# Re-dividing the weight quantization among four stages, and giving its loads more slots

**Profiler page.** One profiled execution on the slowest core, in us unless ns is written; L12 is line 12 of the kernel. 1 busy time (PEld: TensorE's weight loads), 2 busy tenths in 40 slices (PEclk: granted clock), 3 DMA queues, 4 the chain that ended last, 5 costly groups with the idle time before them and its releaser, 6 DMA issues. The chain is left out here.

```text
span 1655.9 us, 15348 instructions; the slowest of 8 cores (1632.9 to 1655.9 us)
## 1 busy us (share of the span) xinstructions
PE 1251.1 (76%) x5440; PEld 537.0 (32%) x5440; DVE 418.9 (25%) x704; ACT 474.9 (29%) x550; POOL 84.7 (5%) x97
## 2 busy tenths in 40 slices
PE   0175189996696676661829779979997999979997
PEld 0021034442232232220303334434443444434443
DVE  1397335003323223232237220012000300031000
ACT  3145023334524434434402224002400241031400
POOL 4253100000000000000010000000000000000000
PEclk9988689998898888785868889999999999989999
DMA  9698752003535545545482155333533244231533
GB/s 186 148 168 143 109 95 52 1 0 118 139 100 184 143 154 156 148 161 147 126 163 40 29 163 179 113 108 104 170 120 110 77 134 146 102 127 32 160 123 119
DMA packets 137051, 198.62 MB, mean 120 GB/s; under 512 B 74096, under 2 KB 82320, under 8 KB 132624
## 3 DMA queue, kind: packets, MB, share of 16 engines
q1 hardware_dynamic: 109312, 142.63, 28.1%
q0 software_dynamic: 27664, 55.00, 17.0%
HBM read 199.76 MB, written 33.56 MB: 141 GB/s over the span
## 5 line engine op out<-in xcount | busy, mean ns | idle before, releaser
L1189 PE MATMUL pb<-bigA,wqA 128*128 128x512 bf16 x1024 | 226.2, 379 | 0.0
L1149 PE MATMUL pb<-xn,xbf 128*128 128x512 bf16 x1024 | 222.5, 380 | 0.0
L1132 PE MATMUL pb<-stm,bigB 128*128 128x512 bf16 x640 | 149.8, 397 | 58.4 <-DVE xa_bf L1005 37.4
L1171 PE MATMUL pb<-rt,projW 128*128 128x512 bf16 x512 | 128.3, 396 | 62.8 <-DVE rt L1010 46.8
L1090 ACT ACTIVATE bigA<-pb,biasL,sc 128x512 bf16<-128x512 f32 x128 | 99.5, 777 | 221.0 <-PE pb L1149 221.0
L1040 DVE SCALAR_TENSOR_TENSOR xf<-pb,biasL,xf 128x512 f32<-128x512 f32 x32 | 24.0, 751 | 479.5 <-PE pb L1189 479.5
L1149 PEld LDWEIGHTS pb<-xn,xbf 128*128 128x128 bf16 x1024 | 100.2, 98 | 121.7
L1189 PEld LDWEIGHTS pb<-bigA,wqA 128*128 128x128 bf16 x1024 | 100.2, 98 | 120.8
L1078 ACT ACTIVATE statsT<-xbf,sc 128x1024 bf16<-128x1024 f32 x64 | 79.4, 1240 | 182.4 <-DMA xbf<-W1T 96.7
L1119 PE MATMUL pb<-xn 128*128 128x512 bf16 x320 | 79.2, 415 | 49.1 <-PEq L924 28.1
L684 PE MATMUL pb<-projW,xn 128*128 128x512 bf16 x512 | 112.6, 382 | 0.0
(11 more groups left out here) (125 smaller groups left out, 943.6 us busy)
## 6 DMA issues: line engine op xcount, KB each, us to landing
xbf<-W1qS SPq DMA_DIRECT2D x128, 256.0 KB, 2.7
wqA<-W2qS SPq DMA_DIRECT2D x32, 1024.0 KB, 4.8
xbf<-W2T SPq DMA_DIRECT2D x32, 512.0 KB, 3.8
xbf<-W1T SPq DMA_DIRECT2D x32, 512.0 KB, 4.1
stm<-kern SPq DMA_DIRECT2D x8, 1024.0 KB, 9.3
bigA<-W2T POOLq DMA_DIRECT2D x32, 256.0 KB, 10.8
bigA<-W1T POOLq DMA_DIRECT2D x16, 512.0 KB, 10.8
xf<-xT SPq DMA_DIRECT2D x4, 2048.0 KB, 8.6
```

The lines of the kernel that those rows point to most:

```text
L1132: got = ti(t.matmul(bank[:, :], bigB[:, i * 1024 + ec * 128: i * 1024 + (ec + 1) * 128], stm[:, i * 512:(i + 1) * 512], start=(n == 0), st ...
L1149: got = ti(t.matmul(bank[:, :], xbf[:, (fc % 4) * 1024 + dc * 128: (fc % 4) * 1024 + (dc + 1) * 128], xn[:, p0:p0 + TS], start=(dc == 0), ...
L1171: got = ti(t.matmul(bank[:, :], projW[:, ec * 1024 + dc * 128: ec * 1024 + (dc + 1) * 128], rt[:, ec * 512:(ec + 1) * 512], start=first, s ...
L1189: got = ti(t.matmul(bank[:, :], wqA[:, (dc % 2) * 4096 + fc * 128: (dc % 2) * 4096 + (fc + 1) * 128], bigA[:, fc * 512:(fc + 1) * 512], st ...
```

**Old kernel.**

| what | us |
|---|---|
| median of 3 runs | 1655.04 |
| the profiled execution's own time | 1657.48 |
| its span, slowest of 8 cores | 1655.9 |

**Computes.**

```python
def _quantize(W):
    gamma = jnp.mean(jnp.abs(W))
    return jnp.clip(jnp.round(W / (gamma + EPS)), -1.0, 1.0)
Wq1 = _quantize(W1)          # W1: 4096 x 1024
Wq2 = _quantize(W2)          # W2: 1024 x 4096
h = jax.nn.relu(jnp.einsum('bsd,fd->bsf', x, Wq1) + b1)
out = jnp.einsum('bsf,df->bsd', h, Wq2) + b2
```

**Modification.** The four stages get 4, 8, 10 and 10 units (8, 16, 20 and 20 halves) in place of 8 units each. The load slots become 2, 3, 4 and 4: the third and fourth lie in the part of `stm` that belongs to key chunks below 4j, which the stage doesn't use. The order of the DMA queue's program is also new: the first loads, one for each slot, are issued at once; then, for each half, the queue waits for the half's addition, issues its store, waits for the store of the half before, and issues the load into that one's slot. The buffers between ScalarE and VectorE stay two.

```diff
         if layer == 0:
+            QUC = [4, 8, 10, 10]
+            u0 = sum(QUC[:j])
+            units_j = list(range(u0, u0 + QUC[j]))
+            NH = 2 * len(units_j)
+            NSL = [2, 3, 4, 4][j]
...
-                want = min(16, (16 * (a - 3)) // (NA - 7)) if a >= 4 else 0
+                want = min(NH, (NH * (a - 3)) // (NA - 7)) if a >= 4 else 0
...
+            stmF2 = stm.ap().bitcast(F32)
 
             def qldF(h):
-                return xbfF[:, (h % 2) * 1024:(h % 2) * 1024 + 1024]
+                s_ = h % NSL
+                if s_ < 2:
+                    return xbfF[:, s_ * 1024:s_ * 1024 + 1024]
+                return stmF2[:, (s_ - 2) * 1024:(s_ - 2) * 1024 + 1024]
 
             def qout(h):
-                return xbf[:, (h % 2) * 2048:(h % 2) * 2048 + 1024]
+                s_ = h % NSL
+                if s_ < 2:
+                    return xbf[:, s_ * 2048:s_ * 2048 + 1024]
+                return stm[:, (s_ - 2) * 2048:(s_ - 2) * 2048 + 1024]
...
-                    prev = QCARRY.get("qst")
-                    for h in range(16):
-                        if h >= 2:
-                            s.wait_ge(qst_q(h - 2)[1], q_qst[h - 2])
-                        elif j > 0:
-                            s.wait_ge(qst_q(14 + h)[1], prev[14 + h])
+                    if j > 0:
+                        for kq, tokq in QCARRY["fin"]:
+                            s.wait_ge(kq, tokq)
+                    for h in range(min(NSL, NH)):
                         q_qld[h] = qld_q(h)[0](s, qldF(h), q_src(h))
-                        if h >= 1:
-                            s.wait_ge(sV, cmb_tok[h - 1])
-                            q_qst[h - 1] = qst_q(h - 1)[0](s, q_dst(h - 1),
-                                                          qout(h - 1))
-                    s.wait_ge(sV, cmb_tok[15])
-                    q_qst[15] = qst_q(15)[0](s, q_dst(15), qout(15))
-                    QCARRY["qst"] = q_qst
+                    for h in range(NH):
+                        s.wait_ge(sV, cmb_tok[h])
+                        q_qst[h] = qst_q(h)[0](s, q_dst(h), qout(h))
+                        hl = h - 1 + NSL
+                        if h >= 1 and hl < NH:
+                            s.wait_ge(qst_q(h - 1)[1], q_qst[h - 1])
+                            q_qld[hl] = qld_q(hl)[0](s, qldF(hl), q_src(hl))
...
-                        u = 8 * j + h // 2
+                        u = units_j[h // 2]
```

More of the change, by code:

```diff
@@ L827, in attn_tile @@
                     qdone += 1
-            while qdone < 16:
+            while qdone < NH:
                 vplan.append(("q", qdone))
@@ L834, in attn_tile @@
             v_res = [0] * 8
-            cmb_tok = [0] * 16
+            cmb_tok = [0] * NH
             v_xa = 0
@@ L856, in attn_tile @@
             s_mask = [0] * NS
-            sg_tok = [0] * 16
+            sg_tok = [0] * NH
             for e in splan:
@@ L927, in attn_tile @@
             q_w2 = [0] * 8
-            q_qld = [0] * 16
-            q_qst = [0] * 16
+            q_qld = [0] * 64
+            q_qst = [0] * 64
             @blk.sync
@@ L936, in _ @@
                 if layer == 0:
-                    prev = QCARRY.get("qst")
-                    for h in range(16):
-                        if h >= 2:
-                            s.wait_ge(qst_q(h - 2)[1], q_qst[h - 2])
-                        elif j > 0:
-                            s.wait_ge(qst_q(14 + h)[1], prev[14 + h])
-                        q_qld[h] = qld_q(h)[0](s, qldF(h), q_src(h))
-                        if h >= 1:
-                            s.wait_ge(sV, cmb_tok[h - 1])
-                            q_qst[h - 1] = qst_q(h - 1)[0](s, q_dst(h - 1),
-                                                          qout(h - 1))
-                    s.wait_ge(sV, cmb_tok[15])
-                    q_qst[15] = qst_q(15)[0](s, q_dst(15), qout(15))
-                    QCARRY["qst"] = q_qst
+                    if j > 0:
+                        for kq, tokq in QCARRY["fin"]:
+                            s.wait_ge(kq, tokq)
+                    for h in range(min(NSL, NH)):
+                        q_qld[h] = qld_q(h)[0](s, qldF(h), q_src(h))
+                    for h in range(NH):
[5 more added lines that the diff above has]
+                            q_qld[hl] = qld_q(hl)[0](s, qldF(hl), q_src(hl))
+                    fin = {}
+                    for h in range(NH):
+                        fin[qst_q(h)[1].name] = (qst_q(h)[1], q_qst[h])
+                    QCARRY["fin"] = list(fin.values())
                 if layer == 1:
```

**Predicted.** TensorE waits for VectorE's evictions behind additions that wait for loads; with four slots the DMA engines come next. Gains of about 14, 15, 17 and 17 us sum to about 63 us: 1592 us, 8 times in 10 between 1565 and 1622.

**Outcome.** Change in run time: -3.2%.

The kernel after the change takes 1603.61 us (median of 9 runs) beside 1655.05 us before (10 runs): a ratio of 0.9682, 95% interval 0.9662 to 0.9701, so 51.4 us or 3.2% faster. One run of each kernel, 1810.04 us before and 1696.18 after, fell in a slower state and stays out of the ratio. The profiled execution took 1601.96 us; its slowest core, core 2, has a span of 1600.4 us, where the slowest before had 1655.9.

What follows compares the result with a forecast made beforehand.

Steps and rivals of the forecast that it cites:

- stage 0 and stage 1 gain 14 and 15 us: Attention stages 0 (eight halves, 72 us under 85 of matmuls) and 1 (three slots, about 4 us a half): about 14 and 15 us gained.
- stages 2 and 3 gain 17 us each: Last two attention stages, four slots: 20 halves go from 16 x 5.3 = 85 us to 68, about 17 us gained each.
- the round trip with four slots: Stages 2 and 3: load, two signs, store, addition and issues, 10.6 us in all, allow 2.7 us a half with four slots.
- The DMA term: With four slots the DMA engines are next: 54 us less some 6 for x, so 3.0 us a half.
- the forecast pace of 3.4 us: Time of a half with four slots, stages 2 and 3: taken as an estimate above the DMA engines' 3.0 us.
- The other side: Transfers slow each other, a half still takes 5.3 us: stages 2 and 3 21 us longer, about 1677 us; no separate chance.

**Why the prediction was right.**

The forecast was 1592 us, 63 us less; measured were 1603.61 us, 51.4 us less (a ratio of 0.9682, interval 0.9662 to 0.9701). The direction and the mechanism held; two terms of the sum were mis-sized.

**The main cause is the load slots.** Before, with two slots, a half of the weights was signed every 5.1 to 5.4 us because its slot's round trip (load, two signs, addition, store) was shared by two. VectorE's evictions stand behind the additions in its program, so TensorE waited. With three slots the pace is 4.2 us, with four 3.2. With the slots and the new queue order alone, 16 halves in every stage, stages 1, 2 and 3 shortened by 60.1 us together; with the division alone, two slots everywhere, the kernel took 1683.99 us and was 1.4% slower than before (1660.51 us beside it). Taking one slot away again in stage 2 lengthened that stage from 95.7 to 109.6 us. The new queue order is no rival for the gain: in stage 0, where it came without more slots, it cost 33.4 us.

**The division only repairs what the new order does with two slots.** In stage 0, which has no unused space for a third slot, the new order issues a load only behind the addition of the half before, and the pace went from 5.40 to 8.34 us; with 16 halves the stage took 152.9 us in place of 119.5. With eight it takes 106.2, of which the matmuls (some 85) and the gap behind them (9.4) are 94. Put together from two runs, the old stage 0 (119.5) and the stages 1 to 3 that have slots and 16 halves (99.5, 87.5, 93.2) come to 399.7 us, against 399.9 after the change. So moving halves to later stages seems to have gained nothing beyond that repair; but that mix was not run as one kernel, nor the added slots under the old queue order.

**Step that held: stage 0 and stage 1 gain 14 and 15 us.** They gained 13.3 and 13.6. In both, the result section now takes 31.1 us, as long as its matmuls.

**Step that was mis-sized: stages 2 and 3 gain 17 us each, because 20 halves at 3.4 us replace 16 at 5.3.** They gained 12.6 and 20.4. The pace was forecast well (3.4 us, measured 3.23), but the gain of a stage isn't the difference of those products. What holds TensorE is the additions ahead of the last R eviction in VectorE's program: in stage 2 there were 10 of 16 and now 13 of 20, and the front (the stage up to its first result matmul) went from 63.4 to 53.6 us. Two runs bear this out: 13 additions ahead at the old pace, with the division alone, made it 77.6 us, and 10 at the new pace, with the slots and 16 halves, 44.5. The rest stand between the result matmuls, which need 31.1 us anyway; there the waits fell by 2.4 us in stage 2 (35.4 to 33.0) but by 8.2 in stage 3 (43.0 to 34.8), where the last result group no longer waits 6 us for the last addition. The two errors nearly cancel: 59.9 us over the stages, 63 forecast.

**Term that was mis-sized: the round trip with four slots, put at 2.7 us a half and so clear of the DMA engines' 3.0.** The DMA term held: from the first refilled slot to the results of stage 3 the engines were busy 95% of the time, 3.07 us of each half's 3.24. But the round trip stood beside it, not below it, for two reasons. It was shared by three loads and not by four, as the queue waits for the next half's addition before it refills a slot (49.6 us of waiting for additions in stage 2, 6.1 for stores); and a load landed in 5.4 us there, not in 4.1. With stores in rows of 2 KB the DMA time of a half fell to 2.55 us and the pace only to 3.12, while the queue waited for additions as before (1.82 us a half, 1.71 with short rows): that is the round trip. With the second sign cut to 64 columns, so a round trip 0.8 us shorter, the pace stayed at 3.33 us with the engines 97% busy: that is the engines. With a fifth slot in stage 3 the queue no longer waited for any addition, the engines were busy all the time, and the pace was 3.06 us, all of it their time. That the forecast pace of 3.4 us was close is partly luck: it was 3.0 and a margin for which no reason was given.

**The other side, loads and stores that slow each other until a half takes 5.3 us again, did not come.** They do slow each other: a load of 512 KB landed in about 4.0 us at a DMA share of 55%, and in 5.4 to 5.7 us in stages 2 and 3 with slots (16 halves). But that was some 1.5 us on a round trip that is now shared by three.

**The gain per core and the time.** The stages' sum fell by 59.9 us as a median of cores; the slowest core's span fell by 55.5 (its own stages by 56.5, what follows by 3.2, less 4.2 for a later entry into the first stage); the median of runs fell by 51.4. Why the runs gained less than the stages is not shown.

**What to carry to other kernels.**

Count the transfers that are really on their way: a queue that waits for the next item's result before it refills a slot keeps one fewer in flight than it has slots, and with two slots that is one (8.34 us a half in place of 5.40). And when relieving one resource changes nothing, look whether another stands at the same pace before you call the first one free: here long rows alone and a shorter second sign alone each brought 0.2 us a half at most. The Trainium skill ("Trainium Kernel Development and Optimization", Best Practices) advises to double-buffer so that DMA overlaps with compute; here two buffers left the load's round trip in sight, and four brought the pace from 5.2 to 3.2 us.

Where side work is interleaved with evictions in one engine's program, cost it by the items that stand ahead of the eviction that releases the next phase, not by their total. And see from which stage there is room to take: moving work into stages that wait for that same work gives nothing until its pace is better.

**What was not expected of the hardware.**

A third less of ScalarE's work on each half, a quarter of the DMA packets, or a fifth slot each changed stages 2 and 3 by little (0.1 to 5.2 us). The wait moved and did not go: in stage 3 the queue waited 0.73 us a half for stores to land after the change, 1.70 with the shorter second sign and 2.10 with the fifth slot, while its wait for additions fell from 1.71 to 1.08 and to nothing. A store of 256 KB landed in 4.0 us with four slots and in 5.1 with five. With four slots the first signs of the halves loaded in advance follow at 2.45 us in stage 3, and from then on at 3.2.
